# Self-attention in row and column tiles of TensorE, with inverses turned by feature

**Profiler page.** The page is one execution under the profiler, slowest core; times in us unless marked ns, Lnnn a source line. Parts: engine busy times, 40 slices in busy tenths (PEclk is TensorE's granted clock), DMA queues, the critical chain, the costliest instruction groups (busy, mean ns, idle before and its releaser), DMA issues. The chain is left out here.

```text
span 3459.1 us, 60045 instructions
## 1 busy us (share of the span) xinstructions
PE 3245.5 (94%) x20043; PEld 2732.1 (79%) x20043; DVE 2349.3 (68%) x4174; ACT 1959.9 (57%) x4179; POOL 847.6 (25%) x962
## 2 busy tenths in 40 slices
PE   6899999999999999999899999996899799999995
PEld 5788878788887888888678888885677688888884
DVE  7567676676767666676767777778666466666675
ACT  4676767676676767767544444443566344444441
POOL 0222122322113231222533333332110122222221
PEclk9999999999999999999899999998899799999998
DMA  2211111010111101111211111000000100001001
GB/s 79 71 32 43 40 40 40 29 41 28 46 36 44 34 26 41 37 46 34 71 31 44 37 32 31 31 17 29 25 0 0 52 31 31 32 31 42 32 1 46
DMA packets 112673, 124.21 MB, mean 36 GB/s; under 512 B 10513, under 2 KB 68258, under 8 KB 112370
## 3 DMA queue, kind: packets, MB, share of 16 engines
q1 hardware_dynamic: 112370, 120.30, 11.4%
HBM read 113.98 MB, written 6.29 MB: 35 GB/s over the span
## 5 line engine op out<-in xcount | busy, mean ns | idle before, releaser
L2273 DVE SCALAR_TENSOR_TENSOR mb_conv<-mb_padded,mb_conv_w,mb_conv 128x512 f32<-128x512 f32 x480 | 359.6, 751 | 99.9 <-ACT mb_conv L2112 57.9
L298 PE MATMUL mb_ps_x<-held_ctx_hi,held_wide_hi 128*128 128x256 f32 x1024 | 302.0, 295 | 11.5 <-ACT mb_gate L2142 11.5
L1807 POOL TENSOR_TENSOR mb_hid<-mb_hid,mb_dt 128x512 f32<-128x512 f32 x128 | 133.3, 1046 | 642.1 <-ACT mb_hid L2133 642.1
L299 PE MATMUL mb_ps_x<-held_ctx_lo,held_wide_hi 128*128 128x256 f32 x1024 | 289.8, 283 | 0.0
L300 PE MATMUL mb_ps_x<-held_ctx_hi,held_wide_lo 128*128 128x256 f32 x1024 | 289.6, 283 | 0.0
L298 PE MATMUL mb_ps_x<-held_ctx_hi,mb_wx_hi 128*128 128x512 f32 x640 | 268.6, 420 | 4.2 <-PEq L145 4.2
L921 ACT ACTIVATE xa_probs<-xa_masked,xa_softmax 128x128 f32<-128x128 f32 x512 | 199.8, 391 | 123.6 <-DVE xa_softmax L1098 123.6
L300 PE MATMUL mb_ps_x<-held_ctx_hi,mb_wx_lo 128*128 128x512 f32 x640 | 254.7, 398 | 0.0
L299 PE MATMUL mb_ps_x<-held_ctx_lo,mb_wx_hi 128*128 128x512 f32 x640 | 254.5, 398 | 0.0
L914 ACT ACTIVATE xa_o_hi<-xa_ps_o 128x512 fp32r<-128x512 f32 x128 | 76.5, 598 | 313.1 <-PE xa_ps_o L300 313.0
L1818 POOL TENSOR_TENSOR mb_squares<-mb_squares 128x256 f32<-128x256 f32 x128 | 123.2, 962 | 514.9 <-ACT mb_squares L2163 514.8
(11 more groups left out here) (413 smaller groups left out, 9561.7 us busy)
## 6 DMA issues: line engine op xcount, KB each, us to landing
held_raw_a<-L_attn_in_proj_w SPq DMA_DIRECT2D x144, 256.0 KB, 2.7
held_raw_kv<-L_attn_out_proj_w SPq DMA_DIRECT2D x64, 256.0 KB, 3.1
held_raw_a<-L_xattn_wq SPq DMA_DIRECT2D x8, 1024.0 KB, 5.4
held_raw_a<-L_xattn_wo SPq DMA_DIRECT2D x8, 1024.0 KB, 5.2
held_raw_a<-L_xattn_Wq SPq DMA_DIRECT2D x8, 1024.0 KB, 5.4
held_raw_a<-L_xattn_Wo SPq DMA_DIRECT2D x8, 1024.0 KB, 5.3
mb_segment<-mb_sum_rows SPq DMA_DIRECT2D x256, 8.0 KB
mb_segment<-mb_sum_cols SPq DMA_DIRECT2D x256, 8.0 KB
```

The source lines that it names most:

```text
L298: nc.tensor.matmul(dst, a_hi, b_hi, start=first, stop=False)
L299: nc.tensor.matmul(dst, a_hi, b_lo, start=False, stop=False)
L1807: nc.gpsimd.tensor_tensor(rows, rows, over(dt[:, b, heads_of], 2, PH), ALU.mult).then_inc(s_hdt, 1)
L2273: nc.vector.scalar_tensor_tensor(out=conv[:, part, :], in0=padded[:, part, j:j + P], scalar=taps[j], in1=conv[:, part, :], op0=ALU.mult, o ...
```

**Old kernel.**

| what | value |
|---|---|
| time, median of 3 | 3461.73 us (3459.95 to 3468.04) |
| profiled execution | 3460.9 us, span 3459.1 us |
| busy, whole span | TensorE 94%, VectorE 68%, ScalarE 57% |
| self-attention: one sequence, 2500.94 to 2531.27 us | 30.33 us: TensorE 29.92 busy, VectorE 19.46, ScalarE 18.73 |
| granted TensorE clock in that stretch | 1.00 |
| spread of the keys, one step (L1468) | 1.22 us |
| first scores, last values of the stage | 2449.2 us, 2698.9 us |

**Reference program.**

```python
q = (x @ wq).reshape(b, s, H, HD)
k = (x @ wk).reshape(b, s, H, HD)
v = (x @ wv).reshape(b, s, H, HD)
q = _apply_rotary(q, cos, sin)
k = _apply_rotary(k, cos, sin)
scores = jnp.einsum('bqhd,bkhd->bhqk', q, k) * scale
scores = jnp.where(causal[None, None], scores, jnp.finfo(scores.dtype).min)
probs = jax.nn.softmax(scores, axis=-1)
out = jnp.einsum('bhqk,bkhd->bqhd', probs, v).reshape(b, s, d)
return out @ wo
```

**Change tried.** Keys are spread into 128 x 512, four heads to a row of blocks: the upper 64 features hold heads 0 to 3, the lower 64 hold heads 4 to 7, and each half of the scores contracts over its 64 rows. Values are kept twice, with the heads of the other parity zero, and become the stationary operand with 32 columns; the turned probabilities stream, and two heads fill 32 partitions of `ps_o`, which now lies by feature. The inverses are widened to 128 x 512, turned by TensorE, copied by ScalarE, and multiply `ps_o`. The heads are no longer turned. The scaling on VectorE moves from the step's end in step 1 to the start of step 2.

```diff
...
-        v = sb("sa_v", [P, D])
-        spread, masked = ([raw[k][:, 2 * i:2 * i + 2, :].rearrange("p c (h k) -> p (c h) k", k=P) for i in range(2)]
-                          for k in range(2))
+        v = sb("sa_v", [P, 2, D])
+        masked = [raw[1][:, 2 * i:2 * i + 2, :].rearrange("p c (h k) -> p (c h) k", k=P) for i in range(2)]
+        spread = [raw[0][:, i, :].rearrange("p (i k) -> p i k", k=P) for i in range(2)]
+        of_four = sb("sa_of_four", [P, HT // 2])
...
-        total, inv = (sb("sa_" + n, [P, H]) for n in ("total", "inv"))
-        o = sb("sa_o", [P, D])
+        total, inv = sb("sa_total", [P, H]), sb("sa_inv", [P, D])
+        inv_T, oT = (sb("sa_" + n, [P, D]) for n in ("inv_T", "oT"))
         oT_hi, oT_lo = (sb("sa_" + n, [P, KT * P], F32R) for n in ("oT_hi", "oT_lo"))
...
+        s_of_four = sem("sa_sof_four")
...
+                nc.gpsimd.memset(v[:], 0.0).then_inc(s_zero, 1)
...
                     pe.wait_ge(s_m, n)
                     for half in range(2):
                         part = slice(half * HT // 2, (half + 1) * HT // 2)
-                        last = nc.tensor.matmul(ps_s[:, part, :], qkT[:, c * P:(c + 1) * P], spread[c % 2][:, part, :],
+                        rows = slice(half * P // 2, (half + 1) * P // 2)
+                        last = nc.tensor.matmul(ps_s[:, part, :], qkT[rows, c * P:(c + 1) * P], spread[c % 2][rows],
                                                 start=True, stop=True)
                     last.then_inc(s_s, 1)
...
                     pe.wait_ge(s_exp, n * HT + HT)
                     pe.wait_ge(s_probsT, n)
-                    if c == 2 and has(b - 1):
-                        pe.wait_ge(s_olo, b)
+                    if c == 1 and has(b - 1):
+                        pe.wait_ge(s_inv_T, b)
                     if c == 3 and has(b + 1):
                         pe.wait_ge(s_qkT, b + 2)
                     for j in range(HT):
...
                         pe.wait_ge(s_v, b + 1)
                         if has(b - 1):
                             pe.wait_ge(s_o, b)
-                    for j in range(HT):
-                        cols = slice((c * HT + j) * DH, (c * HT + j + 1) * DH)
-                        last = nc.tensor.matmul(ps_o[:, cols], probsT[:, j * P:(j + 1) * P], v[:, cols], start=True, stop=True)
+                    for i in range(2):
+                        for r in range(HT // 2):
+                            j = 2 * r + i
+                            rows = slice(32 * r, 32 * r + 32)
+                            last = nc.tensor.matmul(ps_o[rows, c * P:(c + 1) * P], v[:, i, c * P + 32 * r:c * P + 32 * r + 32],
+                                                    probsT[:, j * P:(j + 1) * P], start=i == 0, stop=i == 1)
                     last.then_inc(s_pv, 1)
-                def turn_heads(b, n):
-                    pe.wait_ge(s_o, b + 1)
+                def turn_inverses(b, n):
+                    pe.wait_ge(s_inv, b + 1)
                     pe.wait_ge(s_probsT, min(n - 1, N) if isinstance(n, int) else n - 1)
                     for c in range(KT):
-                        last = nc.tensor.transpose(ps_T[:, c * P:(c + 1) * P], o[:, c * P:(c + 1) * P], ident[:])
-                    last.then_inc(s_oT, 1)
+                        last = nc.tensor.transpose(ps_T[:, c * P:(c + 1) * P], inv[:, c * P:(c + 1) * P], ident[:])
+                    last.then_inc(s_turned, 1)
                 def output(b):
...
                     if c == 1 and has(b + 1):
                         project(b + 1, 1, s_proj)
-                    if c == 2 and has(b - 1):
-                        turn_heads(b - 1, n)
+                    if c == 1 and has(b - 1):
+                        turn_inverses(b - 1, n)
                     if c == 2 and has(b + 1):
                         project_values(b + 1)
                     if c == 3 and has(b + 1):
...
                     act.wait_ge(s_projv, b + 1)
                     if has(b - 1):
                         act.wait_ge(s_pv, b * KT)
-                    nc.scalar.activation(v[:], ps_qkv[:, 2 * D:3 * D], ACT.Copy).then_inc(s_v, 1)
+                    if isinstance(b, int) and b == 0:
+                        act.wait_ge(s_zero, 1)
+                    for i in range(2):
+                        dst, src = (ap.rearrange("p (n two d) -> p n two d", two=2, d=DH)[:, :, i, :]
+                                    for ap in (v[:, i], ps_qkv[:, 2 * D:3 * D]))
+                        last = nc.scalar.activation(dst, src, ACT.Copy)
+                    last.then_inc(s_v, 1)
                 def take_probs(n):
                     act.wait_ge(s_pT, n + 1)
                     act.wait_ge(s_pv, n)
                     nc.scalar.activation(probsT[:], ps_T[:], ACT.Copy).then_inc(s_probsT, 1)
+                def take_inverses(b):
+                    act.wait_ge(s_turned, b + 1)
+                    act.wait_ge(s_o, b)
+                    nc.scalar.activation(inv_T[:], ps_T[:, 0:D], ACT.Copy).then_inc(s_inv_T, 1)
                 def take_heads(b):
-                    act.wait_ge(s_oT, b + 1)
+                    act.wait_ge(s_o, b + 1)
                     act.wait_ge(s_y, b)
-                    nc.scalar.activation(oT_hi[:], ps_T[:, 0:KT * P], ACT.Copy).then_inc(s_ohi, 1)
+                    nc.scalar.activation(oT_hi[:], oT[:], ACT.Copy).then_inc(s_ohi, 1)
                 def exponentials(n, b, c):
                     act.wait_ge(s_negmax, n + 1)
...
                     n = b * KT + c
                     if has(n - 2, N):
                         take_probs(n - 2)
+                    if c == 1 and has(b - 1):
+                        take_inverses(b - 1)
                     if c == 2 and has(b - 1):
                         take_heads(b - 1)
                     if c == 3 and has(b + 1):
...
                         dve.wait_ge(s_qkT, b + 1)
                     if has(n - 2, N):
                         dve.wait_ge(s_s, n - 1)
-                    nc.vector.tensor_tensor(spread[c % 2][:], over(qkT[:, D + c * P:D + (c + 1) * P], 1, HT),
-                                            over(blocks[:], 2, P), ALU.mult).then_inc(s_spread, 1)
+                    nc.vector.tensor_tensor(spread[c % 2], over(qkT[:, D + c * P:D + (c + 1) * P], 1, HT // 2),
+                                            over(of_four[:], 2, P), ALU.mult).then_inc(s_spread, 1)
                 def softmax_max(n, c):
                     dve.wait_ge(s_s, n + 1)
...
                 def invert_totals(b):
                     dve.wait_ge(s_exp, b * H + H)
                     if has(b - 1):
-                        dve.wait_ge(s_o, b)
-                    nc.vector.reciprocal(inv[:], total[:]).then_inc(s_inv, 1)
+                        dve.wait_ge(s_turned, b)
+                    nc.vector.reciprocal(inv[:].rearrange("p (h d) -> p h d", d=DH), over(total[:], 2, DH)).then_inc(s_inv, 1)
                 def scale_heads(b):
-                    dve.wait_ge(s_inv, b + 1)
+                    dve.wait_ge(s_inv_T, b + 1)
                     dve.wait_ge(s_pv, b * KT + KT)
                     if has(b - 1):
-                        dve.wait_ge(s_oT, b)
-                    nc.vector.tensor_tensor(o[:].rearrange("p (h d) -> p h d", d=DH),
-                                            ps_o[:].rearrange("p (h d) -> p h d", d=DH), over(inv[:], 2, DH),
-                                            ALU.mult).then_inc(s_o, 1)
+                        dve.wait_ge(s_olo, b)
+                    nc.vector.tensor_tensor(oT[:], ps_o[:], inv_T[:], ALU.mult).then_inc(s_o, 1)
                 def split_heads(b):
                     dve.wait_ge(s_ohi, b + 1)
-                    nc.vector.tensor_tensor(oT_lo[:], ps_T[:, 0:KT * P], oT_hi[:].bitcast(F32), ALU.subtract).then_inc(s_olo, 1)
+                    nc.vector.tensor_tensor(oT_lo[:], oT[:], oT_hi[:].bitcast(F32), ALU.subtract).then_inc(s_olo, 1)
                 def add_output(b):
                     dve.wait_ge(s_y, b + 1)
...
                     n = b * KT + c
                     if c == 0 and has(b - 1):
                         invert_totals(b - 1)
+                    if c == 2 and has(b - 1):
+                        scale_heads(b - 1)
                     if has(n, N):
                         softmax_max(n, c)
                     if has(n + 1, N):
                         spread_keys(n + 1, b if c < KT - 1 else b + 1, (c + 1) % KT)
                     if c == 1 and has(b + 1):
                         rotate(b + 1)
-                    if c == 1 and has(b - 1):
-                        scale_heads(b - 1)
                     if c == 2 and has(b - 1):
                         split_heads(b - 1)
                     if c == 3 and has(b - 1):
...
+                nc.vector.tensor_tensor(of_four[:], blocks[:, 0:HT // 2], blocks[:, HT // 2:HT], ALU.add).then_inc(s_of_four, 1)
+                dve.wait_ge(s_of_four, 1)
...
```

(5 more changed lines are left out.)

**Effect.** The edit saved 0.97% of the run time.

The changed kernel takes 3430.01 us (median of 4, 3426.43 to 3432.45) against 3462.09 us: a ratio of 0.9903, with a 95% interval of 0.9890 to 0.9917. That is 32.1 us less, and nearly all of the gain lies in the self-attention. From its first scores to the last addition of its output the profiles show 258.1 us before (2449.2 to 2707.3) and 228.0 us after (2446.8 to 2674.8), 30.1 of the 32.8 us by which the spans of the two profiles differ (3459.1 and 3426.3).

What follows compares the result with a forecast made beforehand. The prediction took TensorE to bound the self-attention: 32 us saved over 32 steps, less 8 us for the reciprocal and perhaps 3 us for tile shapes, gave about 21 us saved, 3440 us, range 3418 to 3456.

Steps and rivals of the forecast that it cites:

- TensorE bounds the stage: Self-attention: TensorE sets the pace, busy 29.92 of 30.33 us a sequence, if VectorE and ScalarE deliver in time.
- The gain of the values: Self-attention step: 16 value instructions in four column tiles take 1.0 to 1.1 us, not 1.71; saves 0.6 to 0.7.
- The gain of the scores: Self-attention step: four score instructions in two row tiles save 0.2 to 0.7 us of about 1.72; 0.35 taken.
- TensorE's work in all: Self-attention: values and scores together save 1.0 us a step, 32 us over 32 steps.
- The reciprocal: Ahead of the first step's softmax: about 3.4 us over 512 elements, charged 1 us a sequence, 8 us in all.
- ScalarE's added copy hides: Self-attention: the copy added on ScalarE, about 0.6 us a sequence, costs no time.
- The 3 us for changes of tile shape: TensorE in self-attention: changes of tile shape cost perhaps 3 us more in all.
- The forecast of the end: Whole kernel: about 21 us saved net, 3440 us, range 3418 to 3456.
- The strongest way to a slower kernel: Self-attention: no tile overlap, shape changes about 0.25 us each, long reciprocal's wait; about 3485 us; chance of slower 0.08.

**Why the prediction was right in direction and range, and wrong in its terms.**

The time fell by 32.1 us, from 3462.09 to 3430.01. The main cause is that small matmuls of the self-attention now run in several tiles of TensorE at the same time, in a stage that TensorE bounds. (The stage has eight sequences of four steps, 0 to 3, with eight heads to a step.) A kernel with the same instructions (those of the values in another order) but all scores in the first row tile and all values in the first column tile took 3467.35 us: the value instructions of a step went from 0.57 back to 1.86 us, the scores from 1.06 to 1.92, and a middle sequence from 27.09 to 32.33. That is one run, but its trace shows the same in every middle sequence.

- **TensorE bounds the stage: right for the kernel before.** One sequence fell from 30.33 to 27.08 us as TensorE's busy time fell from 29.92 to 23.97. The other engines' busy time even rose a little (VectorE 19.46 to 20.35, ScalarE 18.73 to 19.07). After the change TensorE idles for 3.11 of the 27.08 us, so there the other two hold it up.
- **The gain of the values, 0.6 to 0.7 us a step: too small.** The price was taken from two column tiles in the Mamba stage (1.03 us for 16 instructions of 128 columns) as an upper bound and then used as the price. Four column tiles took 0.57 us, so 1.14 us a step came off, less some 0.1 to 0.2 for the neighbours, as the transposes behind take 1.02 us to the next start instead of 0.90. The Trainium skill, "TensorEngine Tiling (Array Packing)", under "Key Properties", says that different tiles can load weights and multiply in parallel; the trace agrees, 0.57 us in four tiles against 1.86 in one.
- **The gain of the scores, 0.35 us a step: too small.** The reason given was that the two instructions of one tile still follow each other. Two pairs side by side nearly halve the time even so: 1.06 us to the next start in two tiles against 1.92 in one. With the price in the matmul behind them the four took about 1.17 us instead of 1.72, so 0.55 us came off. With the scores alone changed the kernel took 3447.09 us, 14.7 us less than before.
- **TensorE's work in all:** forecast 1.0 us a step, 32 us. Measured 5.95 us in a middle sequence, which is 1.49 a step and, as an estimate, about 48 us over eight sequences.
- **The reciprocal: its length right, its price slightly low.** 3.4 us was forecast and 3.35 measured; 1 us of wait a sequence was charged, and 1.29 us stood in a middle sequence, with up to 3.9 us in the last. With the reciprocal over 32 sums and a copy that widens it (0.35 and 0.43 us) the kernel took 3415.98 us, 14 us less than the change. A middle sequence took 25.71 us instead of 27.09. So the long reciprocal gave back 1.38 us a sequence, about 11 us over eight as an estimate, not 8; a part of the other 3 us lies in the first two sequences, where the granted clock was 0.96 with the short reciprocal and 0.92 with the long one.
- **"ScalarE's added copy hides": wrong as a statement on waits.** ScalarE waits for the turned inverses and copies them ahead of the exponentials of step 1, and TensorE then waits 1.40 us a sequence for the copy of the values and 0.28 us for the inverses. With that copy on VectorE the wait for the values fell to 0.2 us, but the kernel took 3432.82 us, and a wait of 1.67 us for the probabilities of step 2 took its place. From the scores of that step to the copied probabilities it takes 8.2 us in the changed kernel, and TensorE gets there after 7.0 us once it no longer stops for the values. So the 1.40 us are not simply the price of the copy; they hid a chain through VectorE and ScalarE that an average busy share of two thirds did not show. What an order of these steps without either wait would give was not tried.
- **The 3 us for changes of tile shape: no line of a trace stood behind them, and they were small against what one run gives.** In the kernel with all in one tile, which has the same shapes and no overlap, TensorE's work in a middle sequence rose from the 29.92 us before to 32.33, 0.6 us a step or about 19 us over 32 steps, as an estimate that also holds any other difference between the instructions. In the changed kernel this price is already inside the 5.95 us.
- **The forecast of the end, 21 us, was low and inside its range by luck, because errors on both sides partly cancelled:** about 16 us of TensorE's gain were missed, and about 14 of the waits (2.7 us more idle a sequence, some 22 us, against 8). Eight middle sequences would have gained 26 us, as an estimate, and the stage gained 30.1. The first two sequences gained less than that rate, 4.2 us (57.8 to 53.7), and the last with its output more, 9.7 us (49.3 to 39.6). In that last stretch the granted clock of TensorE was 0.76 before and 0.83 after, which no step of the forecast held; how much of the 9.7 us it gave stays open.

The strongest way to a slower kernel, that tiles do not overlap, did not occur. The kernel that forced it came to 3467.35 us, not 3485. The price charged there for the changes of shape, 0.25 us each and two or three a step, had no line behind it either, but it fits the 0.6 us a step. The time stayed lower because the long reciprocal waits behind a TensorE that is late itself (no idle time in a middle sequence), and because the last sequence with its output took 41.4 us instead of 49.3, at a granted clock of 0.96 instead of 0.76.

**What to carry to other kernels.**

A stage that TensorE bounds by small matmuls gains from putting them in different tiles, and the swap of operands alone gains nothing; it is the second tile that saves. When TensorE gets faster, walk the other engines' order step by step: an operation that stands ahead of the next softmax can hold TensorE up, even on an engine that is idle for a third of the time. Here a reciprocal of 3.35 us in place of one of 0.35 and a copy of 0.43 cost 1.38 us a sequence. And before a wait is removed, look for the chain behind it that it hides. Take the reciprocal of the few sums and widen it with a copy, rather than the reciprocal of widened sums.

**What the runs showed of the hardware.**

- A reciprocal on VectorE in float32 costs about six times a multiplication per element: (3353 - 353) / 480 = 6.25 ns, against (1220 - 686) / 512 = 1.04 ns for the spread of the keys. The Trainium skill, "VectorE: DVE Perf Modes", under "First, the fixed hardware budget", says that the reciprocal runs as an iterative division with a repeat count of 8; no run here shows the repeat count itself, and the time of an element in the trace is 6 times that of the multiplication.
- Four column tiles gave 1.86 / 0.57 = 3.3 times the speed of one, from the first start to the start of the transposes behind; two row tiles gave 1.92 / 1.06 = 1.8.
- Swapping the operands alone gained nothing. A value instruction that streams 128 columns in one tile takes 1.86 / 16 = 0.12 us to the next, and one that streamed 16 columns on the whole array took 1.71 / 16 = 0.11 us.
- A change of tile shape has a price. In one tile the values took 1.86 us against 1.71 for the untiled form before, and the scores about 2.0 against 1.72: 0.15 to 0.3 us a group, as an estimate from these differences, which also hold any other difference between the instructions.
